# The place of the third group's scores in TensorE's order, in the attention of a fused block

## The diff under test

In TensorE's body of a batch, the scores of the third group (index 2) are issued ahead of the next batch's first query projection (index 2) in place of behind it. The orders of the other engines and all waits stay as they are.

```diff
                     pe_probs_transpose(pe, b, 0)
+                    pe_scores(pe, b, u, 2)
                     if prep:
                         pe_project(pe, b + 1, 2)
-                    pe_scores(pe, b, u, 2)
                     if route:
                         pe_router_transpose(pe, b - 1, 1 - u)
                     pe_probs_transpose(pe, b, 1)
```

## The program it belongs to

```python
x = rmsnorm(hidden_states, ln1_w)
q = (x @ wq).reshape(B, S, HQ, D).transpose(0, 2, 1, 3)   # HQ = 16 heads of D = 128
k = (x @ wk).reshape(B, S, HKV, D).transpose(0, 2, 1, 3)  # HKV = 4: four groups of four query heads
v = (x @ wv).reshape(B, S, HKV, D).transpose(0, 2, 1, 3)
...
q = q * cos + rotate_half(q) * sin
k = k * cos + rotate_half(k) * sin
...
scores = jnp.einsum('bhqd,bhkd->bhqk', q, k) / jnp.sqrt(jnp.float32(D))
scores = jnp.where(causal, scores, jnp.float32(-1000000000.0))
attn = jax.nn.softmax(scores, axis=-1)
o = jnp.einsum('bhqk,bhkd->bhqd', attn, v).transpose(0, 2, 1, 3).reshape(B, S, HQ * D)
x = resid + o @ wo
```

## Baseline

| | |
|---|---|
| median of three runs | 997.79 us (997.45 to 998.31) |
| profiled execution, time | 998.68 us |
| profiled execution, span | 996.9 us |
| TensorE matmuls busy | 847.0 us (85%) |
| VectorE busy | 692.0 us (69%) |
| ScalarE busy | 377.2 us (38%) |
| GpSimd busy | 488.9 us (49%) |

### Profiler output for the unedited kernel

How to read it: one execution, slowest core, us unless ns; L and a number is a source line. 1 busy time by engine, 2 the same in 40 slices (tenths; PEclk the granted TensorE clock), 3 DMA queues, 4 the chain that set the end, 5 groups by cost and what they waited for, 6 DMA issues and landing times.

```text
span 996.9 us, 19969 instructions
## 1 busy us (share of the span) xinstructions
PE 847.0 (85%) x5733; PEld 628.0 (63%) x5734; DVE 692.0 (69%) x1579; ACT 377.2 (38%) x1176; POOL 488.9 (49%) x664
## 2 busy tenths in 40 slices
PE   0799999996699999999999999999895898898910
PEld 0244444443588788788888888888774677777700
DVE  5477777773578899988888988888752443343345
ACT  1133333332134443434443343443442444444500
POOL 7444444410222666556566555666641666666610
PEclk9999999998899999999999999999997999999965
DMA  7766666661920111101111111111316444334366
GB/s 216 189 170 170 169 169 164 158 192 55 314 71 7 43 44 44 38 32 42 42 42 42 37 37 37 42 49 43 122 43 201 138 128 136 120 103 128 92 207 214
DMA packets 77826, 106.96 MB, mean 107 GB/s; under 512 B 11206, under 2 KB 60621, under 8 KB 77520
## 3 DMA queue, kind: packets, MB, share of 16 engines
q1 hardware_dynamic: 61248, 74.14, 26.8%
q0 software_dynamic: 10560, 24.80, 6.8%
q10 hardware_dynamic: 5968, 7.42, 2.4%
HBM read 62.73 MB, written 47.77 MB: 111 GB/s over the span
## 4 chain that ended last, share of the span: by engine, by line
DVE 21%; PE 20%; issue 16%; POOL 13%; DMA 3%; ACT 1%; POOLq 1%; DVEq 0%; ACTq 0%; SPq 0%
PE banks L720 8%; POOL y_rows L1599 8%; DVE r_sin L859 7%; PE banks L761 4%; PE banks L750 3%; DVE r_cos L859 3%; PE banks L734 2%; POOL tick_p L617 2%; POOL x_rows L1003 2%; DMA out_x<-p_t 2%; DVE zr L844 1%; DVE prod L946 1%; PE banks L743 1%; DVE fnegmax L870 1%; POOL gu L978 1%
## 5 line engine op out<-in xcount | busy, mean ns | idle before, releaser
L978 POOL TENSOR_TENSOR gu<-r_cos,r_sin 128x512 f32<-128x512 f32 x80 | 102.3, 1278 | 169.6 <-DVE r_sin L859 169.4
L720 PE MATMUL banks<-h_t,wq_sb 128*128 128x128 f32 x1024 | 127.6, 278 | 12.4 <-DVE r_sin L859 12.4
L720 PEld LDWEIGHTS banks<-h_t,wq_sb 128*128 128x128 f32 x1024 | 120.5, 192 | 24.9 <-DVE r_sin L859 17.2
L327 DVE TENSOR_REDUCE negmax<-banks 128x2 f32<-128x512 f32 x128 | 84.6, 684 | 53.5 <-PE banks L446 51.8
L549 ACT ACTIVATE probs<-banks 128x1024 f32<-128x1024 f32 x64 | 65.6, 1025 | 136.5 <-PE banks L481 136.5
L761 PE MATMUL banks<-wo_sb,gu 128*128 128x256 f32 x512 | 117.1, 382 | 0.0
L1599 POOL DMA_INDIRECT y_rows<-y_out,wkv_sb x96 | 96.0, 1000 | 39.7 <-POOL tick_p L617 35.2
L859 DVE TENSOR_TENSOR r_sin<-banks,tab 64x512 f32<-64x512 f32 x160 | 110.2, 689 | 5.0
L819 ACT ACTIVATE pr<-banks,fnegmax 128x128 f32<-128x128 f32 x256 | 90.6, 369 | 38.7 <-DVE fnegmax L870 38.7
L1275 PE MATMUL banks<-gu,xt_t 128*128 x384 | 102.8, 391 | 0.8 <-DVE hid L1523 0.6
L761 PEld LDWEIGHTS banks<-wo_sb,gu 128*128 128x128 f32 x512 | 94.7, 190 | 11.8 <-ACT gu L833 0.2
(11 more groups left out here) (174 smaller groups left out, 1618.2 us busy)
## 6 DMA issues: line engine op xcount, KB each, us to landing
wkv_sb<-x_rows SPq DMA_DIRECT2D x96, 129.0 KB, 2.1
x_rows<-blank SPq DMA_DIRECT2D x32, 258.0 KB, 4.7
wo_sb<-y_rows SPq DMA_DIRECT2D x16, 512.0 KB, 4.7
q_stack<-q_dram SPq DMA_DIRECT2D x32, 192.0 KB, 3.8
k_stack<-k_dram SPq DMA_DIRECT2D x32, 192.0 KB, 4.1
dn<-in_wed SPq DMA_DIRECT2D x1, 4096.0 KB, 23.9
k_dram<-k_parts SPq DMA_DIRECT2D x48, 64.0 KB
q_dram<-q_parts SPq DMA_DIRECT2D x48, 64.0 KB
```

Source lines behind the costliest of these rows:

```text
L327: nc.vector.tensor_reduce(negmax[:, :, h:h + 1].rearrange("p t a -> p (t a)"), sc_b[h % 2].rearrange("p (t l) -> p t l", t=2), AX.X, ALU.m ...
L720: last = nc.tensor.matmul(pj_b[c % 2][:, j * S:(j + 1) * S], w[:, t, at:at + D], h_t[:, t], start=(t == 0), stop=(t == KT - 1))
L978: nc.gpsimd.tensor_tensor(dst.rearrange("p h s -> p (h s)"), r_cos[:], r_sin[:], ALU.add).then_inc(fs["rope"], 1)
```

## A guess before measuring

TensorE and VectorE were taken to share the limit. TensorE's possible gain of about 11 us was not expected to reach the end; a loss of 15 x 0.1 = 1.5 us gave 999 us, range 995 to 1003 us.

## Measured

The kernel needs nearly the same time, 0.28% more.

The changed kernel took 1001.39 us (median of 8 executions, 999.36 to 1002.27) against 998.14 us of the kernel before on the same chip (median of 8): a ratio of 1.0028, with a 95% interval of 1.0017 to 1.0040. The profiled execution took 1001.55 us.

The account below looks back on a forecast made before the run.

Parts of the forecast that it names:

- the 1.5 us: Start of the next batch's first query projection: starts later since scores overfill TensorE's idle time, about 0.1 us x 15 batches.
- expected hidden gain: TensorE ahead of that projection: filling 0.71 us idle in 15 batches, about 11 us, waited away before the fourth group's transposes.
- VectorE can't use the earlier scores: VectorE's order: third group's maximum stands behind the rotation that waits 0.17 us for the projection; then 1.34 us for exponentials.
- up to 0.4 us of shortage: TensorE ahead of the projection: 1.10 us of scores don't fit 0.71 us idle, so it starts up to 0.4 us later.
- 0.2 to 0.3 us by estimate: Taken off the projection's delay: modelled ends overstate TensorE's lateness, and an unwaiting projection runs 1.9 instead of 2.05 us.
- feared other side: VectorE's wait for the projection: the whole 0.4 us shortage passes into every batch, 15 x 0.4 = 6 us, about 1004 us.

## Afterwards

### Why the prediction was about right

The forecast was no gain, some 0.1 us of loss per batch, 999 us in all with 995 to 1003 as its range, and slower by over 0.2% with a chance of 0.35. Measured were 1001.39 us against 998.14, a ratio of 1.0028 (1.0017 to 1.0040). The mechanism held, and the loss came the way the 1.5 us pointed; the size of that term was too small. The outcome given the highest chance, within 0.2% (0.50), was missed by a little: 0.28% slower.

**Main cause.** The moved scores take 1.10 us of TensorE and fill its idle time ahead of the next batch's first query projection. Where that idle time is too short, the projection starts late. VectorE rotates this projection next, in most batches already waited for it, and passes the delay on through the rest of the batch: its waits for projections rose from 3.1 to 5.9 us in 420 us of the stage, and the attention stage grew by 2.74 us.

**The expected hidden gain: rightly ruled out.** TensorE idled 9.2 us in 13 batches ahead of this projection, and filling that looks like a gain of 11 us over 15. The prediction said that TensorE would wait it away again for the fourth group's normalized probabilities. It did wait it away, but mostly at a place that the prediction doesn't name: after the change it idled 9.5 us for ScalarE's copy of the second group's transposed probabilities and 2.6 us for the fourth group's normalized ones in the same stretch. Both hang on VectorE's order: ScalarE makes that copy only behind the third group's exponentials, which in one batch waited 1.97 us for VectorE's maximum. That this room is worthless was shown by putting 0.44 us per batch of repeated transposes into it: the stage took 436.53 us against 436.51 without them, in one profiled execution each (the median of the whole kernel was 1003.36 us, 2 us above the changed kernel's; where those went is not known). The same transposes ahead of the projection made the stage 442.35 us. It isn't TensorE's amount of work that sets the period but the time at which the projection is done.

**Why VectorE can't use the earlier scores: rightly said, and shown.** In the changed kernel the third group's scores are done by 425.0 us in one batch, yet VectorE takes their maximum at 429.23 us, behind the rotation in its fixed order, and then waits 1.48 us for their exponentials:

```profile
427.06 0.69 DVE L859 TENSOR_TENSOR r_cos<-banks,tab 128x512 f32<-128x512 f32 x1 [0.18 <-PE banks L720]
...
429.23 0.69 DVE L870 TENSOR_REDUCE fnegmax<-banks 128x4 f32<-128x512 f32 x1
...
431.49 0.18 DVE L877 RECIPROCAL rsums<-sums 128x4 f32<-128x4 f32 x1 [1.48 <-ACT pr L819]
```

(VectorE's timeline, changed kernel.) With that maximum put ahead of the rotation as well, the kernel took 985.22 us, ratio 0.9865 against before (0.9837 to 0.9892). The maximum moved without the scores was not tried. The Trainium skill says (TensorE: Matmul & The Clock Gate, under Architectural detail) that VectorE works its queue strictly in order and that only TensorE can pull weight loads ahead; the 4.2 us between those scores' end and their maximum agrees.

**The size: the term that was mis-sized.** The prediction took the mean idle time of 0.71 us from 1.10 us of scores, called it up to 0.4 us of shortage, and took off 0.2 to 0.3 us by estimate, which left 0.1 us per batch, 1.5 us. The estimate of 0.26 us (1.10 - 0.84) was good: batches grew by 0.84 us less the idle time ahead of the projection, never by less than nothing. The mean was the fault, and the rounding to 0.1: 0.84 less 0.71 is 0.13 us, or 2.0 us over 15 batches, where the same rule counted batch by batch gives 2.8. The stretch from which the mean came left out batch 0, which had 0.06 us of idle time and lost 0.79 us, and the mean hid batch 1, which had 0.22 us and lost 0.61. Most steady batches alternated between 0.65 us (loss about 0.19) and 0.91 us or more (no loss). A cost that is clipped at zero isn't that of the mean. With the scores ahead in batches 0 and 1 alone, the stage was already 1.51 of the 2.74 us longer.

**The feared other side** (0.4 us in each batch, 1004 us) had the right path and too large a size: it would have needed the listed idle time to be all the room there is, and to be alike in every batch.

**One batch off the rule.** Batch 2 had 0.69 us of idle time and lost nothing, where the rule gives 0.15. There, in the kernel before, VectorE came to the second group's normalization only at 335.77 us, 1.9 us after the projection's start and not 0.25 us as in the batches after it, so it wasn't waiting for the projection. That this is the reason is read from the two traces; no run tried it. Batches 13 and 14 kept to the rule (0.11 and 0.13 us), though VectorE's timeline of the changed kernel lists no wait there: a multiplication that took 0.35 us before (L907) took 1.47 us and fills the time.

### What to carry to other kernels

Idle time of the busiest engine is a gain only if what it does there is read earlier as well: look up where the consumer's fixed order takes it, and move both. Work put ahead of a wait is free only up to that wait's length in each single iteration, so list the idle time by iteration, the first ones too, and sum what is over, not the mean. An engine at 85% busy may still be the one that waits: here TensorE at 85% and VectorE at 69% over the whole kernel met once a batch, and VectorE's order held the chain.

### What was not expected of the hardware

The idle time that the profile lists for TensorE understated the room: 1.10 us of scores behaved as 0.84 us against it. Some of this may be that the ends of matmuls are modelled; the products right behind the 0.68 us wait are listed with 1.12 us, and with 1.02 us where that wait is gone. No run takes the two apart.

VectorE's normalization took about 1.55 us in place of 0.69 where it ran beside GpSimd's addition of the rotated halves. In the six traces of this case, from 268 to 712 us, 94 normalizations met such an addition and took 1.36 to 1.66 us; the 269 others took 0.69 us. GpSimd's timeline of the changed kernel, beside a normalization from 425.34 us that took 1.55 us:

```profile
425.00 1.33 POOL L978 TENSOR_TENSOR gu<-r_cos,r_sin 128x512 f32<-128x512 f32 x1 [0.70 <-DVE r_sin L859]
```

With the maximum moved ahead, a second normalization of the batch met such an addition (1.56 us), and the mean of all of them from 270 to 660 us rose from 888 to 1113 ns. By instruction group, shapes apart, in that kernel (count, busy us, mean ns, idle before):

```profile
L881 DVE TENSOR_TENSOR pn<-pr,rsums 128x512 f32<-128x512 f32 x56 | 62.3, 1113 | 1.9
```

What that cost of the move's gain no run tells. The Trainium skill has this as an exclusive lock on a port pair that the two engines share, taken when a VectorE instruction with two inputs in SBUF meets a GpSimd instruction that reads SBUF, and on which the later one blocks fully (SBUF — State Buffer, under Who interferes with whom). The traces agree: the normalization shown ended at 426.89 us, 0.56 us behind the end of the addition that had begun before it, and all 94 ended 0.54 to 0.56 us behind it, whether they had begun 0.16 or 0.45 us after its start. It is the addition's end that released them; why the rest is 0.55 and not the whole 0.69 us is not shown.
